# Block table read once into registers, a ring of twelve row blocks, and attention norms one group later

### What does this kernel compute?

```python
# layer 0: mixture of experts, 8 experts, top 2, and a shared expert
router_logits = x @ Wr
probs = softmax(router_logits)
routing_weights, selected = top_k(probs, 2)
C = einsum('tk,tke->te', routing_weights, one_hot(selected, 8))
expert_out = vmap(lambda wg, wu, wd: (silu(x @ wg) * (x @ wu)) @ wd)(Wg, Wu, Wd)   # hidden 176
out = einsum('te,eth->th', C, expert_out) + sigmoid(x @ Wsg) * shared
x = x + tanh(g_ffn[0]) * out
# layer 1: causal attention, 16 heads of 16, keys and values from the context
x = x + tanh(g_xattn[1]) * mha(layernorm(x), ctx_2048, ctx_2048)
```

### What was edited?

The table's entries are read into registers in batches of 20 on TensorE, VectorE and SyncE before the first block, instead of one `value_load` per use, and the expert number is scaled where it is used. The ring of row buffers has 12 places and is loaded 8 ahead; it lies in another part of the buffer, so it no longer shares memory with the staged weights, and TensorE waits for the weights in place of SyncE. The statistics of group g + 1 are taken in the attention steps of group g, from step 2 on for group 0 and from step 0 on for the others, and ScalarE applies them in steps 3 to 6.

```diff
+REGS_PER_LOAD = 20
+XB = 12
+AHEAD = 8
+NORM_AT = (2, 0, 0)
...
-        xb = [A1[:, 11264 + i * XROW:11264 + (i + 1) * XROW] for i in range(6)]
+        xb = [A1[:, i * XROW:(i + 1) * XROW] for i in range(XB)]
...
+        def table_values(engine, view, top):
+
+            values = []
+            for lo in range(0, NBLK, REGS_PER_LOAD):
+                hi = min(lo + REGS_PER_LOAD, NBLK)
+                _, got = nc.values_load_multi_w_load_instructions(
+                    view[0:1, lo:hi], [engine], min_val=0, max_val=top,
+                    skip_runtime_bounds_check_because="the table's entries are bounded where it is made")
+                values.extend(got)
+            return values
...
+            row_at = table_values(mybir.EngineType.SP, trow, X_ROWS - P)
             sp.wait_ge(rows_zeroed, 16 * (2 * E - 1))
             sp.wait_ge(rows_scattered, 16 * 2 * B)
 
             def block_in(i):
-                if i < 6:
-                    if i < 4:
-                        sp.wait_ge(xsL_ready, NCHUNK)
-                else:
-                    sp.wait_ge(y_made, i - 5)
-                at = sp.value_load(trow[0:1, i:i + 1], min_val=0, max_val=X_ROWS - P)
-                sp.dma_start(xb[i % 6], x_d[bass.ds(at, P), :]).then_inc(blk_loaded[i % 6], 16)
+                if i >= XB:
+                    sp.wait_ge(y_made, i - XB + 1)
+                sp.dma_start(xb[i % XB], x_d[bass.ds(row_at[i], P), :]).then_inc(blk_loaded[i % XB], 16)
...
-            for i in range(4):
+            for i in range(AHEAD):
                 block_in(i)
             for i in range(NBLK):
-                if i + 4 < NBLK:
-                    block_in(i + 4)
+                if i + AHEAD < NBLK:
+                    block_in(i + AHEAD)
                 block_out(i)
...
-                    if more and k < BG:
-                        if k == 0:
+                    if more and 3 <= k < 3 + BG:
+                        if k == 3:
                             act.wait_ge(qT_turned, BG * (g + 1))
-                        c_norm_one(g + 1, k)
+                        c_norm_one(g + 1, k - 3)
...
             def blk_out(i):
 
-                col = dve.value_load(tcol[0:1, i:i + 1], min_val=D, max_val=D + E - 1)
                 dve.wait_ge(bdown_ready, i + 1)
...
             def c_steps(g, more):
                 norm = Steps()
-                if g + 2 < G:
-                    rows_complete(g + 2)
-                    norm = c_norm(BG * (g + 2), BG * (g + 3))
...
                 for k in range(8):
+                    if more and k == NORM_AT[g]:
+                        rows_complete(g + 1)
+                        norm = c_norm(BG * (g + 1), BG * (g + 2))
...
-                    norm.take(3 if more else 6)
+                    norm.take((3, 3, 8, 8)[k % 4] if more and g == 0 else 3 if more else 6)
+                    if more and k == 3:
+                        norm.take_all()
...
-            rows_complete(1)
-            norm = c_norm(BG, 2 * BG)
-            norm.take(4)
             c_shift(0, 0)
-            norm.take(3)
-            c_shift(0, 1, norm)
-            c_shift(0, 2, norm)
-            norm.take_all()
+            c_shift(0, 1)
+            c_shift(0, 2)
...
             def blk_gate_up(i):
-                at = pe.value_load(t16[0:1, i:i + 1], min_val=0, max_val=(E - 1) * RANK)
                 pe.wait_ge(bxL_ready, i + 1)
...
                         mm = nc.tensor.matmul(GU[i % 2][:, 0:2 * EF], xX[:, i % 2, k * P:(k + 1) * P],
-                                              w[:, k, :, :, bass.ds(at, RANK)], start=(m == 0), stop=(m == 5))
+                                              w[:, k, :, :, bass.ds(expert[i] * RANK, RANK)], start=(m == 0), stop=(m == 5))
...
             def blk_down(i):
-                at = pe.value_load(t256[0:1, i:i + 1], min_val=0, max_val=(E - 1) * D)
                 pe.wait_ge(bhL_ready, i + 1)
...
                         mm = nc.tensor.matmul(DB[i % 2][:, 0:D], hX[:, i % 2, a0:a0 + P],
-                                              w[:, bass.ds(at, D)], start=(m == 0), stop=(m == 5))
+                                              w[:, bass.ds(expert[i] * D, D)], start=(m == 0), stop=(m == 5))
...
             def blocks():
                 pe.wait_ge(table_ready, 1)
+                pe.wait_ge(xsL_ready, NCHUNK)
+                expert.extend(table_values(mybir.EngineType.PE, tcol, E - 1))
                 pe.wait_ge(h_ready, 1 + SJ * PRE)
                 pe.wait_ge(b_done, 1 + 2 * PRE)
                 blk_turn(0)
```

More of the change, by code:

```diff
@@ L227, in route_views @@
                     slot.rearrange("p (b r) -> p b r", r=2), a.bitcast(BF16).rearrange("p (b e) -> p b e", b=n))
[L229 to L233, removed]
+        (tn_, tni_, tbi_, tblk_, tz_, tprod_, tcum_, tdelta_, twgt_, tm_, te_, tr_, trow_, tcol_) = carve(
+            A1[:, 5120:6144], [E, E, E, E, E, E * E, E, E, E, NBLK * E, NBLK, NBLK, 40, 40])
+        trow_, tcol_ = trow_[:, 0:NBLK], tcol_[:, 0:NBLK]
+        twgt_, tm_, te_, tr_, trow_, tcol_, tz_ = (
+            v[0:1] for v in (twgt_, tm_, te_, tr_, trow_, tcol_, tz_))
+        tni, tbi, tz, trow, tcol = (v.bitcast(I32) for v in (tni_, tbi_, tz_, trow_, tcol_))
         tprod = tprod_.rearrange("p (e f) -> p e f", e=E)
@@ L335, in flamingo_kernel @@
             sem("down_done"), sem("b_done"))
-        blk_loaded, y_stored = [sem(f"blk_loaded{i}") for i in range(6)], [sem(f"y_stored{i}") for i in range(4)]
+        blk_loaded, y_stored = [sem(f"blk_loaded{i}") for i in range(XB)], [sem(f"y_stored{i}") for i in range(4)]
         bx_turned, bxH_ready, bxL_ready, bgu_ready, bsilu_ready, bh_ready = (
@@ L1369, in table_step @@
                 elif i == 14:
-                    step.mark(nc.vector.tensor_scalar(tcol, te_, float(D), None, ALU.add))
+                    nc.vector.tensor_copy(tcol, te_).then_inc(table_ready, 1)
                 elif i == 15:
-                    step.mark(nc.vector.tensor_scalar(t16, te_, float(RANK), None, ALU.mult))
+                    step.mark(nc.vector.tensor_tensor(tdelta_, tcum_, tblk_, ALU.subtract))
                 elif i == 16:
[L1374 to L1377, removed]
                     step.mark(nc.vector.scalar_tensor_tensor(out=tdelta_, in0=tdelta_, scalar=float(P), in1=eoff,
@@ L1380, in table_step @@
                 else:
-                    y_slot_step(i - 19)
+                    y_slot_step(i - 17)
             def block_table():
-                return Steps(table_step, 25)
+                return Steps(table_step, 23)
             def b_low_x(g):
@@ L1466, in blk_low_h @@
                                         ).then_inc(bhL_ready, 1)
+            expert = []
             def blk_out(i):
-                col = dve.value_load(tcol[0:1, i:i + 1], min_val=D, max_val=D + E - 1)
                 dve.wait_ge(bdown_ready, i + 1)
@@ L1473, in blk_out @@
                     dve.wait_ge(y_stored[i % 4], 16 * (i // 4))
-                nc.vector.tensor_scalar(yo[i % 4], DB[i % 2][:, 0:D], xb[i % 6][:, bass.ds(col, 1)], None, ALU.mult
+                nc.vector.tensor_scalar(yo[i % 4], DB[i % 2][:, 0:D], xb[i % XB][:, D:].rearrange("p (e n) -> p e n", n=1)[:, bass.ds(expert[i], 1), 0], None, ALU.mult
                                         ).then_inc(y_made, 1)
             def blocks():
+                expert.extend(table_values(mybir.EngineType.DVE, tcol, E - 1))
                 blk_low_x(0)
@@ L1989, in b_group @@
                 b_down(SJ * g + SJ - 2)
+            expert = []
             def blk_turn(i):
-                pe.wait_ge(blk_loaded[i % 6], 16 * (i // 6 + 1))
+                pe.wait_ge(blk_loaded[i % XB], 16 * (i // XB + 1))
                 if i >= 2:
@@ L1995, in blk_turn @@
                 for k in range(DT):
-                    mm = nc.tensor.transpose(XT[i % 2][:, k * P:(k + 1) * P], xb[i % 6][:, k * P:(k + 1) * P],
+                    mm = nc.tensor.transpose(XT[i % 2][:, k * P:(k + 1) * P], xb[i % XB][:, k * P:(k + 1) * P],
                                              ident[:])
```

### Where does the old version spend its time?

One profiled execution on the slowest core, in us unless ns is written; L12 is line 12 of the kernel. 1 busy time (PEld: TensorE's weight loads), 2 busy tenths in 40 slices (PEclk: granted clock), 3 DMA queues, 4 the chain that ended last, 5 costly groups with the idle time before them and its releaser, 6 DMA issues.

```text
span 893.2 us, 13171 instructions
## 1 busy us (share of the span) xinstructions
PE 724.9 (81%) x4198; PEld 574.7 (64%) x4214; DVE 577.9 (65%) x1221; ACT 309.4 (35%) x539; POOL 256.0 (29%) x256
## 2 busy tenths in 40 slices
PE   2788888587978778877874888997769899999995
PEld 2565666476767656656662555665658788788884
DVE  5879888472356444444353778889457976877764
ACT  2110110154422222222232566875334335334231
POOL 1979777454447000000076810100100000000000
PEclk9999999797979899999995789998679999999997
DMA  8210100132213222222165512120010101001000
GB/s 271 71 50 27 36 24 1 48 95 74 70 56 140 67 78 68 73 73 77 42 110 98 81 50 82 54 85 2 1 47 1 48 25 48 1 24 48 23 1 24
DMA packets 42923, 51.25 MB, mean 57 GB/s; under 512 B 7088, under 2 KB 36976, under 8 KB 42224
## 3 DMA queue, kind: packets, MB, share of 16 engines
q1 hardware_dynamic: 36720, 41.98, 14.9%
q0 software_dynamic: 6144, 8.52, 4.8%
HBM read 36.88 MB, written 13.59 MB: 57 GB/s over the span
## 4 chain that ended last, share of the span: by engine, by line
PE 38%; DVE 16%; DMA 10%; issue 6%; POOL 5%; ACT 5%; SPq 2%; DVEq 0%; ACTq 0%; POOLq 0%
PE bank L2158 21%; DMA A<-x_d 4%; DMA X<-y_d,A 4%; PE bank L2009 3%; PE bank L1946 3%; POOL x_d L635 3%; DVE A L1505 3%; PE bank L2079 2%; DVE small L1495 2%; POOL X L641 2%; PE bank L2030 2%; ACT A L887 2%; PE bank L1996 1%; DMA A<-rows_d 1%; PE bank L2065 1%
## 5 line engine op out<-in xcount | busy, mean ns | idle before, releaser
L2158 PE MATMUL bank<-R 128*128 128x512 f32 (+3 forms) x1080 | 221.3, 365 | 22.4 <-DVE R L1617 6.4
L2158 PEld LDWEIGHTS bank<-R 128*128 128x128 f32 (+1 forms) x1080 | 183.2, 193 | 57.8 <-issue 8.3
L641 POOL DMA_INDIRECT X<-y_d,A x32 | 50.1, 1567 | 172.6 <-DMA y_d<-A 154.6
L1946 PE MATMUL bank<-R 128*128 128x512 f32 x264 | 74.4, 438 | 5.3 <-DVE R L1389 4.3
L1946 PEld LDWEIGHTS bank<-R 128*128 128x128 f32 x264 | 55.8, 218 | 17.5 <-issue 4.4
L2079 PE MATMUL bank<-ident,A 128*128 128x128 f32 x256 | 41.4, 314 | 30.4 <-ACT A L887 30.2
L2009 PE MATMUL bank<-R 128*128 x234 | 52.2, 362 | 13.4 <-issue 13.0
L1854 PE MATMUL bank<-A 128*128 128x256 f32 x128 | 43.2, 420 | 23.6 <-issue 12.4
L586 POOL TENSOR_TENSOR A<-A 128x256 f32<-128x256 f32 x64 | 58.0, 906 | 13.7 <-DVE A L1152 13.6
L2079 PEld LDWEIGHTS bank<-ident,A 128*128 128x128 f32 x256 | 33.4, 161 | 40.0 <-ACT A L887 25.4
L697 POOL TENSOR_TENSOR A<-A 128x512 f32<-128x512 f32 x4 | 5.2, 1288 | 180.1 <-DVE A L1611 180.1
(11 more groups left out here) (274 smaller groups left out, 1376.3 us busy)
## 6 DMA issues: line engine op xcount, KB each, us to landing
A<-x_d SPq DMA_DIRECT2D x39, 132.0 KB, 2.0
y_d<-A SPq DMA_DIRECT2D x39, 128.0 KB, 1.7
A<-rows_d SPq DMA_DIRECT2D x4, 1024.0 KB, 4.6
A<-in_w SPq DMA_DIRECT2D x8, 480.0 KB, 3.7
A<-in_w SPq DMA_DIRECT2D x5, 512.0 KB, 3.8
A<-in_ctx_one SPq DMA_DIRECT2D x8, 272.0 KB, 3.6
A<-in_ctx_half SPq DMA_DIRECT2D x8, 256.0 KB, 2.7
A<-in_ctx_nat SPq DMA_DIRECT2D x4, 512.0 KB, 3.7
```

The lines of the kernel that those rows point to most:

```text
L641: nc.gpsimd.indirect_dma_start(out=X[:, b], out_offset=None, in_=y_d[:, :], in_offset=bass.IndirectOffsetOnAxis(ap=y_slots[:, b, r:r + 1], ...
L1946: mm = nc.tensor.matmul(dst, wX[:, a0:a0 + P], mX[:, k], start=(m == 0), stop=(m == 5))
L2158: mm = nc.tensor.matmul(dst, a, m, start=start and n == 0, stop=stop and n == len(prods) - 1, skip_group_check=skip)
```

### What were the times without the change?

| | |
|---|---|
| median of 3 runs | 894.62 us (890.34 to 896.23) |
| profiled execution, time | 894.95 us |
| its span | 893.2 us |
| TensorE (PE) busy | 724.9 us, 81% |
| VectorE (DVE) busy | 577.9 us, 65% |
| ScalarE (ACT) busy | 309.4 us, 35% |
| GpSimd (POOL) busy | 256.0 us, 29% |
| mean granted TensorE clock | 0.92 |

### What did the forecast say?

TensorE was taken to set the pace in the expert blocks, and VectorE's gather wait to hold the attention's start, both on the path to the end: 894.6 - 28 + 2 - 13 + 3 = 858.6 us; predicted 859, range 847 to 874 us.

### What happened to the run time?

Run time went down by 5.5%.

The changed kernel takes 843.75 us (median of 4 runs, 841.85 to 846.29) against 892.94 us for the kernel before on the same chip. The ratio is 0.9449, with a 95% interval of 0.9403 to 0.9495: about 49 us faster. The forecast was 859 us with a range of 847 to 874 us, so the direction was right and the time lies 3 us under the range. Some executions of one kernel run slower than the rest at a lower granted clock, and the ratios leave those out, so a ratio need not be the quotient of the two medians beside it.

The account below looks back on a forecast made before the run.

Parts of the forecast that it names:

- 28 us off: Expert-block stage: row waits (16.1 us) and issue ahead of the gate and up product (13.0 us) go, together 28 us.
- a floor of about 2.8 us for a block: Expert-block stage on TensorE: two steps less issue and row waits leave 5.67 us, about 2.8 us for one.
- Reads hold up TensorE's queue: Expert-block stage: reading the table once takes two reads per block from TensorE's queue, where issue adds up to 13.0 us.
- Eight loads ahead take the row waits away: Expert-block stage: each load gets about four more block steps, some 11 us, so the 16.1 us of row waits go.
- 2 us back: Before the first block: 39 table values now read in one piece cost 2 us.
- 13 us: Attention start: VectorE no longer waits 13.0 us for group 1's gather; 10 to 14 us saved, say 13.
- 3 us back: Attention: group 2's steps now carry norms, with VectorE nearly full there, costing 3 us.
- The way to end slower: TensorE's sequencer: 12 uncovered multiplications per block cost 47 us, 39 table reads 16 us; end about 918 us; chance 0.03.

### Why was the prediction right in its direction and too small?

**The main cause.** The block stage is 51.1 us shorter (139.33 to 88.24 us from the first to the last of its 39 scaled results), and the other stretches cancel to about 1 us. The cause is two parts of the change of about equal weight: the table's values are in registers instead of being read in TensorE's queue before each use, and the row loads run 8 blocks ahead in a ring of 12 instead of 4 ahead in a ring of 6. With the table read per use again and all else as changed, the kernel took 864.67 us against 843.75 us. With the ring of row buffers back at 6 places and 4 loads ahead, and all else as changed, it took 864.59 us. Over the middle of the stage (from the 10th to the 36th scaled block), for one block:

| kernel | us for a block | TensorE shown busy | shown idle | granted clock |
|---|---|---|---|---|
| before | 3.71 | 2.93 | 0.78 | 0.96 |
| reads per use alone put back | 2.85 | 2.72 | 0.14 | 1.00 |
| small ring alone put back | 2.82 | 2.39 | 0.43 | 1.00 |
| changed | 2.26 | 2.26 | 0.00 | 1.00 |

Whichever part is removed first saves 0.86 to 0.89 us for a block, and the second then 0.56 to 0.59 us. One reason is that the two costs met: the gate and up product begins 0.85 us after the transposes (the median over the stage) in the kernel before, 0.46 us with the reads alone put back, 0.22 us with the small ring alone, and 0.14 us in the changed kernel. Behind a wait for the rows the register read stands uncovered: in the trace of the kernel before this distance is 0.93 us behind such a wait (305.39 to 306.32) and 0.46 us in the next step, which had none (308.62 to 309.08). Another is the clock. In the trace of the kernel before, four of these 26 steps touch stretches at the clock's lower level; the other 22 take 3.59 us each, and by them the first removal saves 0.74 to 0.77 us. From these steps and the stage's last one (6.42 us at a granted clock of 0.73, where the changed kernel took 4.87 us) I estimate that 4 to 5 us of the 51.1 us went with the clock. What brought the clock down there stays open; in the traces of the changed kernel and of all five variants of it it was at its full level from the first to the last scaled block.

**The step that failed: "28 us off" for the block stage, from a floor of about 2.8 us for a block.** I took the waits that the profile shows, 16.1 us on row loads and 13.0 us of issue, as all that could go, and the rest of the step as work. It measured 51.1 us off and 2.26 us for a block. (The floor of 2.8 us against the 3.66 us of a block would have given some 32 us over 39 blocks, so 28 us was low even by it.) The rest of the step wasn't all work: TensorE was shown busy 2.93 us for a block before and 2.26 us after, with the same products. A register read ahead of a product delays it, and while the delay is shorter than the shown duration of the matmul before it, the profile calls it busy: with the reads put back, the gate and up product began 0.51 us after the transposes with no idle time shown, and 0.14 us after them without the reads. Of the some 0.6 us that the reads cost for a block, 0.46 us is shown as busy and 0.14 us as idle.

**Reads hold up TensorE's queue: right.** With the reads per use put back on TensorE alone the kernel took 864.2 us, the same as with all three engines' reads (864.67 us). VectorE's and SyncE's reads, beside TensorE's, added nothing that shows in the stage (109.1 us with all, 109.5 us with TensorE's alone).

**Eight loads ahead take the row waits away: right.** TensorE's waits for row loads are gone from the block stage after. That 4 ahead would have been too few at the new pace was confirmed by the run with the small ring.

**"2 us back" for reading the table in one piece: too small.** Before the first block TensorE now idles 7.84 us in place of 3.15 us, which is 4.7 us. The kernel with per-use reads on all engines idles 3.17 us there. With TensorE's reads per use and SyncE's table in one piece, the idle time was 5.21 us and ended on the row load: SyncE issued the first load 2.9 us after TensorE's last product there, and 1.0 us after it with all reads per use, so SyncE's own read delays the first load too. In the profiled executions this cost doesn't show in the first stretch of time, since the stage ahead of it ended 5.0 us earlier in the trace after; it ran at a granted clock of 0.89 against 0.87 (181 to 290 us). That end moves from run to run: in three later runs that leave this stage as in the changed kernel it came between 281.1 and 287.4 us, where it was 283.9 us after and 288.9 us before.

**"13 us" for the earlier start of the attention: 10.3 us.** The wait of 13.02 us for the gather of group 1 is gone, and VectorE waits 3.38 us for the scores instead, inside the 10 to 14 us that I gave.

**"3 us back" for the norms in the attention's steps: this failed, it was 11.3 us.** The 32 softmax steps take 149.5 us from first to last in place of 138.1 us. With the norms put back to their old place the kernel took 844.67 us, 0.9 us from the changed one: the earlier start is worth nothing in the end. I had looked at VectorE's load and missed an order. ScalarE now applies a norm at the end of the step ahead of the one in which TensorE transposes it. There it comes behind the exponential that ScalarE makes in that step, and TensorE transposes the normed tile ahead of that exponential's result, so that all of the chain waits for the norm too. TensorE waited 14.4 us in 11 waits for it. With ScalarE's part one step earlier, and VectorE's statistics finished one step earlier for it, these waits went and the 32 steps took 141.6 us, at a granted clock of 0.89 against 0.86. The clock explains little of the 7.9 us: in two kernels with the attention as changed, one with the table read per use and one with the small ring, the 32 steps took 147.6 us at 0.90 and 147.5 us at 0.88. So about 6 us went with this wait. Whether the kernel as a whole gains them isn't shown, as its timed runs spread too widely (828.11 to 843.59 us).

**The way to end slower** was the multiplication of the expert number for each of 12 products of a block. It isn't visible: the six gate and up products take 1.24 us after and 1.25 us before. The 39 values in one piece, priced there at 16 us, cost 4.7 us. The two prices added to the 858.6 us give 921 us, not the 918 us named.

**The total came nearer than its parts.** The block stage brought some 25 us more than the 26 us that the prediction had for it with its table read (51.1 and 0.4 us), and the attention, forecast to bring 10 us, cost 1 us. That the time lies only 3 us under the range is in part luck: two errors of opposite sign.

### What carries over to other kernels?

On an engine that sets the pace, compare the starts of neighbouring instructions and not only the idle time between them: what a register read, or another instruction of the queue, costs can lie inside "busy". Where a stage has a loop of buffers and a queue cost, price both together; taking away either one alone brought 27 us (891.96 to about 864.6 us) of the 48 to 49 us for both, and the two don't add. When work is moved to a later step, check how far its last part, here ScalarE's, stands ahead of its reader: the earlier start brought 10.3 us and the attention's steps gave 11.3 us back, about 6 us of it by this short distance.

### What did the runs show of the hardware?

Two register reads for a block on TensorE cost 0.59 us with no other wait around (2.85 against 2.26 us for a block), the larger part ahead of the product that follows short transposes (0.51 against 0.14 us) and 0.20 us ahead of the down product (1.28 against 1.08 us). Taking the values of 39 blocks in batches of 20 cost once: TensorE idled 4.7 us longer ahead of the first block (7.84 against 3.15 us).

GpSimd can hold VectorE up over a tiny instruction. The timeline of both in the changed kernel (the rows between are left out):

```profile
459.98 4.98 POOL L694 TENSOR_TENSOR R<-A,R 128x960 f32 x2
...
460.89 4.12 DVE L1510 TENSOR_SCALAR small<-small 128x8 f32<-128x8 f32 x1
```

The VectorE instruction takes 0.17 us in other steps and 4.12 us here. It ends at 465.01 us, and GpSimd's two end at 464.96 us. The Trainium skill, page "SBUF — State Buffer", section "Who interferes with whom", lists `tensor_scalar` among the operations that can take the port pair that both engines share, and says that whichever comes second is blocked until the first is done. The trace agrees, with these 4.12 us; VectorE waited here until both of GpSimd's instructions, one right behind the other, were done. The kernel before has a stretched VectorE instruction at its own place, 3.46 us at 511.12 us, so this is no part of the difference.
